# Re-ordering the start-up transfers, filler products and step slots of a fused cross-attention and mixture-of-experts layer

### What does this kernel compute?

```python
def layer(x, ctx, mask, Wq, bq, Wk, bk, Wv, bv, Wo, bo, Wp, sim, temp, W1, b1, W2, b2):
    n = layernorm(x)
    q, k, v = heads(n @ Wq + bq), heads(ctx @ Wk + bk), heads(ctx @ Wv + bv)
    scores = q @ k.T / sqrt(128) + mask * -1e9
    x = x + merge(softmax(scores) @ v) @ Wo + bo
    n = layernorm(x)
    g = l2norm(n @ Wp.T) @ l2norm(sim).T / temp          # 8 experts
    comb = softmax over the two largest g, else 0
    for e in range(8):
        x = x + comb[e] * (gelu(n @ W1[e] + b1[e]) @ W2[e] + b2[e])
    return x
```

### What was edited?

The three bias loads go from ScalarE's queue to the head of SyncE's. The second mask load is issued with the first, the third to fifth ahead of the key copies, the last two after the shift, without the wait for the query copies that stood there; the context of the next batch is loaded ahead of the second head group's key copies. The first batch's query copies go from GpSimd (`send_first`) to ScalarE, in two places among its steps. Four mask steps move two slots forward (to slots 0, 1, 2 and 4). `FILL` has 12 in place of 8 after the third mask, and the 3 + 3 + 6 fillers between the waits of `stacked` go. Some entries of `MIXED_SLOTS` move forward by two.

```diff
@@ -44,11 +44,11 @@
 BOUND_SLOT = 32
 NORM_SLOT = 15
 COMBINE_SLOT = 25
-MIXED_SLOTS = [29, 29, 31, 31, 33, 33, 35, 35, 37, 37, 39, 39, 41, 43, 45, 47]
+MIXED_SLOTS = [27, 27, 29, 31, 31, 33, 33, 35, 35, 37, 39, 39, 41, 43, 45, 47]
 DOWN_SLOTS = [57, 57, 59, 59, 61, 61, 63, 63]
 BUFFERS = 9
 WARM = 8
-FILL = {("kT", 3): 2, ("maskT", 0): 2, ("maskT", 1): 6, ("shift", 0): 4, ("maskT", 2): 8}
+FILL = {("kT", 3): 2, ("maskT", 0): 2, ("maskT", 1): 6, ("shift", 0): 4, ("maskT", 2): 12}
 AHEAD = 6
 EXP_LAG = 2
@@ -89,7 +89,7 @@
-    first_batch = [(2, "maskT", 0, 3), (3, "maskT", 0, 4), (4, "maskT", 0, 5), (6, "maskT", 0, 6),
+    first_batch = [(0, "maskT", 0, 3), (1, "maskT", 0, 4), (2, "maskT", 0, 5), (4, "maskT", 0, 6),
                    (5, "xnT0", 0, 1), (9, "xnT0", 0, 2), (11, "q", 0, 1), (13, "q", 0, 2),
                    (29, "simT", 0, 0), (31, "WpT", 0, 0), (33, "WpSim", 0, 0)]
     during = [(0, "maskT", 0, 5), (2, "maskT", 0, 6), (3, "v", 0, 1), (6, "v", 0, 2), (8, "v", 0, 3), (9, "oT", -1, 3),
@@ -439,22 +439,23 @@
                     for i in range(PARTS):
                         sp.dma_start(qstack[i:i + RT + 1:RT, b], shift_part[i][:, :]).then_inc(shift_in, 16)
+                sp.dma_start(bias_rows[EF:EF + 1, :], rows(bq, 1)).then_inc(bias_in, 16)
+                sp.dma_start(bias_rows[EF + 1:EF + 2, :], rows(bk, 1)).then_inc(bias_in, 16)
+                sp.dma_start(bias_rows[0:EF, :], b1.rearrange("e (c p) -> (e c) p", p=P)).then_inc(bias_in, 16)
                 load_ctx(0)
                 for i in range(NK4):
                     sp.wait_ge(ctx_in[i], 16)
-                load_mask(0, 0, 1)
+                load_mask(0, 0, 2)
                 sp.dma_start(xs[:, TT:NT, :], x[1:B].rearrange("b (t p) d -> p (b t) d", p=P)).then_inc(x_in, 16)
                 for dst, src in ((wv[:, :], Wv), (bv_all[:, :], rows(bv, P))):
                     sp.dma_start(dst, src).then_inc(w_in, 16)
-                load_mask(0, 1, 3)
+                load_mask(0, 2, MB)
                 stack_keys(0, 0)
                 place_shift(0)
-
-                sp.wait_ge(qs_in[0], 16 * QDMAS)
-                load_mask(0, 3, NM2)
+                load_mask(0, MB, NM2)
+                load_ctx(1)
                 stack_keys(0, 1)
-                load_ctx(1)
                 stack_keys(0, 2)
                 stack_keys(0, 3)
                 for b in range(B):
@@ -516,16 +517,6 @@
                                  (wo[:, :], Wo), (tiny[:, 0:1], bass.AP(temp.tensor, temp.offset, [[0, P], [1, 1]]))):
                     pool.dma_start(dst, src).then_inc(wrest_in, 16)
-                def send_first():
-
-                    pool.wait_ge(qsplit_done, PARTS)
-                    pool.dma_start(q_three[0], qparts[:, :, 0:S]).then_inc(q_out, 16)
-                    pool.dma_start(q_two[0], qparts[:, 0:PARTS - 1, 0:S]).then_inc(q_out, 16)
-                    pool.wait_ge(q_out, 16 * 2)
-                    for kp in range(PARTS):
-                        for a in range(2):
-                            pool.dma_start(*query_rows(0, 1, kp, a)).then_inc(qs_in[0], 16)
-
                 def stack_last_parts():
                     pool.wait_ge(ksplit_done, 1)
@@ -587,7 +578,6 @@
                                             ALU.subtract).then_inc(shift_ready, 1)
-                send_first()
                 stack_last_parts()
                 pool.wait_ge(ve_ready, 2)
                 nc.gpsimd.tensor_tensor(rstd[:, TT:NT], var_eps[:, TT:NT], minus_half[:, TT:NT],
@@ -734,15 +724,9 @@
                     pe.wait_ge(ks_in[hg], 16 * (KDMAS * (b + 1) - (HG if hg == 0 else 0)))
                     if hg == 0:
-                        if b == 0 and not exact:
-                            keep_busy(3)
                         pe.wait_ge(k2_in, 16 * HG)
                         pe.wait_ge(ones_in, 16 * 2)
-                        if b == 0 and not exact:
-                            keep_busy(3)
                         pe.wait_ge(qs_in[min(b, 1)], 16 * QDMAS)
-                        if b == 0 and not exact:
-                            keep_busy(6)
                         pe.wait_ge(shift_in, 16 * PARTS * (b + 1))
                 def products(b, hg, ch, to):
@@ -976,13 +960,21 @@
                 act.dma_start(xs[:, 0:TT, :], x[0].rearrange("(t p) d -> p t d", p=P)).then_inc(x0_in, 16)
                 act.dma_start(wq[:, :], Wq).then_inc(q_in, 16)
-                act.dma_start(bias_rows[EF:EF + 1, :], rows(bq, 1)).then_inc(bias_in, 16)
-                act.dma_start(bias_rows[EF + 1:EF + 2, :], rows(bk, 1)).then_inc(bias_in, 16)
-                act.dma_start(bias_rows[0:EF, :], b1.rearrange("e (c p) -> (e c) p", p=P)).then_inc(bias_in, 16)
                 act.wait_ge(ident_ready, 1)
                 nc.scalar.activation(junk[:, 0:1], ident[:, 0:1], ACT.Copy)
                 for n, (kind, b, i) in enumerate(before):
                     misc_step(n, kind, b, i)
+                    if kind == "kT" and i == NK4 - 2:
+
+                        act.wait_ge(qsplit_done, PARTS)
+                        act.dma_start(q_three[0], qparts[:, :, 0:S]).then_inc(q_out, 16)
+                        act.dma_start(q_two[0], qparts[:, 0:PARTS - 1, 0:S]).then_inc(q_out, 16)
+                    if kind == "maskT" and i == 1:
+
+                        act.wait_ge(q_out, 16 * 2)
+                        for kp in range(PARTS):
+                            for a in range(2):
+                                act.dma_start(*query_rows(0, 1, kp, a)).then_inc(qs_in[0], 16)
                 for b in range(B):
                     for slot in range(SLOTS):
```

### What did one profiled run look like?

One profiled execution on the slowest core, in us unless ns is written; L12 is line 12 of the kernel. 1 busy time (PEld: TensorE's weight loads), 2 busy tenths in 40 slices (PEclk: granted clock), 3 DMA queues, 4 the chain that ended last, 5 costly groups with the idle time before them and its releaser, 6 DMA issues.

```text
span 446.3 us, 9686 instructions
## 1 busy us (share of the span) xinstructions
PE 392.3 (88%) x3772; PEld 227.2 (51%) x3772; DVE 360.8 (81%) x593; ACT 314.5 (70%) x405; POOL 81.1 (18%) x156
## 2 busy tenths in 40 slices
PE   6697988589878999998999999999989999988893
PEld 5473323134333555654664555645635565466783
DVE  3767898989789799997988899988899988946332
ACT  2526786669757889777977898688976996865350
POOL 6432035191000011910001205600001000001000
PEclk9998996889899999999999999999989999999998
DMA  6655379804536000044352000134300000000000
GB/s 154 181 136 130 76 239 312 156 2 107 110 65 159 7 2 1 1 111 104 62 119 67 1 1 2 39 84 70 64 14 1 1 1 1 3 0 13 0 1 17
DMA packets 25543, 29.22 MB, mean 65 GB/s; under 512 B 4247, under 2 KB 19597, under 8 KB 25493
## 3 DMA queue, kind: packets, MB, share of 16 engines
q1 hardware_dynamic: 23408, 24.99, 23.4%
q0 software_dynamic: 1616, 3.35, 3.4%
q10 hardware_dynamic: 468, 0.21, 0.2%
HBM read 16.61 MB, written 1.84 MB: 41 GB/s over the span
## 4 chain that ended last, share of the span: by engine, by line
PE 62%; DVE 21%; issue 7%; ACT 3%; SPq 3%; DMA 3%; DVEq 0%; ACTq 0%
PE pv L805 16%; DVE tiles L1248 13%; PE ffn L836 12%; PE ffn L826 10%; PE score L754 10%; PE misc L665 2%; DMA mask_nat<-in_mask_Bx1xSxS_ff_dram 2%; PE misc L681 2%; PE pv L844 2%; PE misc L672 2%; ACT tiles L954 1%; SPq L449 1%; PE misc L659 1%; DVE kmax L1072 1%; DVE xs L1334 1%
## 5 line engine op out<-in xcount | busy, mean ns | idle before, releaser
L1248 DVE TENSOR_TENSOR tiles<-score,maskT 128x1024 f32<-128x1024 f32 (+1 forms) x208 | 248.8, 1218 | 23.9 <-PE score L754 20.6
L954 ACT ACTIVATE tiles<-tiles 128x1024 f32<-128x1024 f32 (+1 forms) x208 | 209.0, 1051 | 19.6 <-DVE tiles L1248 18.4
L805 PE MATMUL pv<-tiles,vals 128*9 128x256 f32 (+1 forms) x1664 | 115.0, 396 | 0.9 <-DVE osum L1308 0.8
L754 PE MATMUL score<-qstack,kstack 51*128 51x256 bf16 (+1 forms) x832 | 84.0, 284 | 14.1 <-DVE tiles L1248 14.1
L754 PEld LDWEIGHTS score<-qstack,kstack 51*128 51x128 bf16 (+1 forms) x832 | 25.2, 97 | 83.3 <-issue 44.6
L836 PE MATMUL ffn<-w,hid 128*128 128x128 f32 x512 | 64.7, 279 | 2.1 <-DVE xs L1334 1.3
L826 PE MATMUL ffn<-xn2T,w 128*128 128x256 f32 x256 | 64.3, 390 | 0.5 <-DVE xs L1334 0.5
L836 PEld LDWEIGHTS ffn<-w,hid 128*128 128x128 f32 x512 | 59.8, 192 | 6.8 <-issue 3.3
L805 PEld LDWEIGHTS pv<-tiles,vals 128*9 128x9 f32 (+1 forms) x1664 | 36.1, 91 | 48.5 <-issue 22.6
L826 PEld LDWEIGHTS ffn<-xn2T,w 128*128 128x128 f32 x256 | 45.3, 190 | 11.9 <-issue 3.9
L963 ACT ACTIVATE hid<-ffn,bias_cols 128x256 f32<-128x256 f32 x64 | 26.7, 468 | 31.1 <-PE ffn L826 29.8
(11 more groups left out here) (186 smaller groups left out, 289.0 us busy)
## 6 DMA issues: line engine op xcount, KB each, us to landing
mask_nat<-in_mask_Bx1xSxS_ff_dram SPq DMA_DIRECT2D x24, 256.0 KB, 4.0
kstack<-kpart SPq DMA_DIRECT2D x64, 75.0 KB
kstack<-kpart SPq DMA_DIRECT2D x64, 50.0 KB
ctx_nat<-in_ctx_dram SPq DMA_DIRECT2D x12, 256.0 KB, 3.7
w<-in_L_ffn_W_dram SPq DMA_DIRECT2D x1, 2048.0 KB, 11.6
kstack<-kpart SPq DMA_DIRECT2D x60, 25.0 KB
q_three<-hid POOLq DMA_DIRECT2D x4, 192.0 KB, 6.2
qstack<-q_three POOLq DMA_DIRECT2D x2, 288.0 KB, 8.3
```

The source lines that it names most:

```text
L754: last = nc.tensor.matmul(to[0:k, a * BANK + j * S:a * BANK + (j + 1) * S], kstack[rt, pair, ch * P:ch * P + k], qstack[rt, b, pair], star ...
L805: last = nc.tensor.matmul(pv[32 * j:32 * j + HD + 1, 0:S], vals[0:k, ch, 4 * hg + j, :], tiles[0:k, g % NB, at:at + S], start=(ch == 0), s ...
L954: nc.scalar.activation(tiles[0:k, g % NB, :], tiles[0:k, g % NB, :], ACT.Exp).then_inc(exp_done, 1)
L1248: return nc.vector.tensor_tensor(tiles[0:k, buffer, :].rearrange("p (h s) -> p h s", h=4), scores[0:k, :].rearrange("p (h s) -> p h s", h= ...
```

### What were the times without the change?

| what | value |
|---|---|
| median of 3 runs | 448.89 us (448.35 to 449.78) |
| profiled execution, its own time | 448.35 us |
| profiled execution, span | 446.3 us |
| TensorE matmuls busy | 392.3 us (88%) |
| VectorE busy | 360.8 us (81%) |
| ScalarE busy | 314.5 us (70%) |
| GpSimd busy | 81.1 us (18%) |
| mean granted clock | 0.963 |
| chain that ended last | TensorE 62%, VectorE 21%, issue 7%, ScalarE 3%, SyncE's queue 3%, DMA 3% |

### Did it help?

The edit cost 0.78% of the run time.

The changed kernel takes 455.32 us (median of 20 runs, 451.81 to 462.21) against 451.44 us for the kernel before in the same comparison (20 runs, 448.35 to 458.01). The ratio is 1.0078, with a 95% interval of 1.0051 to 1.0105: slower by about 3.5 us, where a gain of 2.3 us, to 446.6 us, had been forecast. Some executions of most kernels here run 1.5% and more above its fastest; the medians here count them, the ratios leave them out.

The account below looks back on a forecast made before the run. It took a chain of small steps to bind before the first score product, TensorE and VectorE together after it. 448.9 - 1.8 - 0.8 = 446.3, with 0.3 given back for gaps: 446.6 us, range 443.8 to 449.6.

Parts of the forecast that it names:

- The down products at slot 27 in place of 29 fill gaps or wait for the first gelu: 0 within 0.5.: Expert down products two slots earlier: they fill gaps or wait for the first gelu, changing the time by 0 within 0.5 us.
- The forecast's way to a slower kernel: Start-up: SyncE's queue and ScalarE's issues delay keys and shift 2.5 us, fewer fillers lower the clock; 451 us, slower 0.13.
- minus 1.8: Start-up: the first score product comes at about 28.6 us instead of 30.37, a gain of 1.8 us.
- minus 0.8: Start-up: masks in earlier slots remove part of VectorE's 2.15 us wait for the values step, a gain of 0.8 us.
- the late query copies limit the gain: Start-up: ScalarE sends the query copies after its second mask, so the first score comes at about 28.6 us.
- They land near 27.5: Start-up: the six query copies, sent by ScalarE after its second mask, land near 27.5 us.

### Why was the prediction wrong?

The main cause of the slowdown is `MIXED_SLOTS`. The changed kernel with that list alone put back took 449.67 us, 0.9954 of the kernel before (0.9919 to 0.999), and the kernel before with that list alone changed took 459.01 us, 1.0161 (1.0113 to 1.021). Within it, the first two down products (products with `W2`, which read a gelu's result), moved from slot 29 to 27, wait for ScalarE's first gelu: TensorE's idle time ahead of down products is 10.1 us in place of 2.1. In the traces of the two kernels the three batches with this wait lose 2.7, 1.1 and 1.7 us between slots 24 and 40, 5.5 us in all. The pair moved alone to slot 27 gave 1.0222 (1.0162 to 1.0281); moved to slot 28, 1.0018 (0.9983 to 1.0053), with 2.4 us idle.

- **"The down products at slot 27 in place of 29 fill gaps or wait for the first gelu: 0 within 0.5."** This step failed: the list cost 5.6 us on top of the new start-up, 7.3 us alone. It named the wait but gave it no price, and the trace of before had all that was needed. In the second batch the score product of slot 27 starts at 163.44 us and takes 0.39, so TensorE would be ready for the down products at about 163.8. ScalarE's table load stands at 164.04 for 1.28 us, and four gelus follow from 165.34 in 3.90 us, 0.98 each; the first is done at about 166.3. That is 2.5 us of waiting in each of three batches; 2.7 was measured. That VectorE would not bridge it could be read too: it needs the score product behind the down products.

- **The rest of the list was not looked at.** It moves later expert products forward too, and nothing measured charges the change for it: the pair alone gave 1.0222 (1.0162 to 1.0281) and the whole list 1.0161 (1.0113 to 1.021), and in the changed kernel TensorE waits for VectorE 1.3 us ahead of its down products, as before. With all of the list but the pair, which stayed at 29, the kernel was at 1.009 (1.0048 to 1.0133); but that puts three down products into slot 29, where the changed kernel has one, and the third waited 1.73 us for a bank that VectorE had not read. What the rest of the list costs behind a pair at 27 was not timed by itself.

- **The clock was looked for in the wrong place.** The forecast's way to a slower kernel had a longer SyncE queue hold back keys and shift, and the granted clock fall at the start, with fewer fillers. The shift is placed earlier, at 22.86 us and with the slots put back at 23.98, against 25.28. The clock does fall in the trace of the changed kernel, where TensorE is busy 5.44 of 10 us from 20 to 30 us and the clock is 0.50 from 30 to 45. With the slots put back and the same start-up it was 0.77, and in five traces with the start-up of before it was 0.89, 0.73, 0.91, 0.79 and 0.72, so one trace does not show what the change does to it; and in repeated runs the new start-up with the old slots is faster than the kernel before. Where the clock costs most surely is behind the gelu waits: with the pair alone at 27, the clock is 0.75 and 0.69 in the 5 us behind two of the three waits, sixteen products take 3.55 and 2.74 us in place of 2.02, and those batches lose 3.0 and 3.1 us against 1.4 in the batch that stays at 1.00. With the pair at slot 28 the clock is 1.00 in these stretches. The Trainium skill, TensorE: Matmul & The Clock Gate, "What's actually happening", has the gate follow how busy the array has been recently, at 1.2 or 2.4 GHz; by that rule a wait can cost more than its length. The two batches with 0.75 and 0.69 agree with it, and the third, at 1.00 behind the same wait, shows that the wait does not always bring the lower level.

- **The start-up: "minus 1.8" for an earlier first score and "minus 0.8" for the values step, 2.6 us together.** This held in its sum. With the slots put back the kernel is 2.1 us faster (0.0046 x 451.3; the interval allows 0.5 to 3.7). In its trace the first score product comes at 29.02 us where 28.6 was forecast and 30.37 stood before, and the values step waits 1.11 us in place of 2.15 and starts 2.2 us earlier. The split is not firm, as the trace of the changed kernel, with the same program up to there, has the first score at 30.26 us and the values step 0.5 us later than before. The step that the late query copies limit the gain held too: the first score waits for them, 1.56 and 2.86 us. One link missed: the second mask load, issued ahead of the long issue of the value weights, got into such a block itself, and TensorE still waits for the mask, 3.13 and 2.41 us against 3.57.

- **"They land near 27.5"** was too early: the first score waits for the query copies until 29.0 us in the run with the slots put back and until 30.3 in the trace of the changed kernel. But with these copies on GpSimd's queue again the first score came at 28.92 us, held by the key copies, so the miss cost nothing that the runs can tell (0.9927, 0.989 to 0.9965, against 0.9954, 0.9919 to 0.999, with only the slots put back).

The sum with what was measured: the start-up gives about -2.1 us, the slots +7.3 us alone or +5.6 us on top of the new start-up (1.0078 / 0.9954 = 1.0125), together +3.5 us.

The Trainium skill, ScalarE: Activation LUTs, "What ACT_TABLE_LOAD costs", puts the load at about 1283 ns for a switch to another set; the 1.28 us in these traces agree. Here it stands between the exponentials and the first gelu, and so inside the 2.7 us that the down products waited two slots too early.

### What carries over to other kernels?

When a step moves forward in one engine's fixed order, look up in the old trace when its input is finished by the other engine and when the engine would arrive at the new place: the difference is the new wait, and it counts as often as the loop runs. A "fills gaps" needs a gap at that very place; here the pair waited 2.7 us at slot 27 and 0.18 us at slot 28. And a change that bundles a start-up gain with a new step order should be timed in its parts: here minus 2.1 and plus 5.6 us hid in a plus of 3.5. A part is best taken out so that no new arrangement comes in: the run without the pair at 27 made a slot with three down products that the change never had.

### What did the runs show of the hardware that was not expected?

- A blocked DMA issue stayed at its place in SyncE's queue and not with its transfer: 5.23 us at the value weights, from 7.52 us, before; 4.57 us at the two mask loads, from 7.74 us, after, while the value weights then took 0.54 us to issue. The second mask load was moved ahead of the block and got into it, so TensorE still waits 2.41 us for a mask, against 3.57. What the issue waits for was not tried.
- An idle time of 2.7 us in TensorE was followed by half clock in two batches out of three with the pair at 27, in one of three in the changed kernel (granted clock 0.58 from 171 to 175 us), and in two of three in the kernel before with the whole list, where the sixteen products behind it took 2.76 and 2.45 us in place of 2.02. What decides between them was not tried.
- The same program up to slot 27 of the second batch, in two executions, gave the first score product at 30.26 and 29.02 us and a granted clock of 0.50 and 0.77 from 30 to 45 us.
